# A graph attention kernel on eight cores: relu edges, class tiles split between ScalarE and VectorE, masks in two-operand operations

**Profile.** How to read it: one execution, slowest core, us unless ns; L and a number is a source line. 1 busy time by engine, 2 the same in 40 slices (tenths; PEclk the granted TensorE clock), 3 DMA queues, 4 the chain that set the end, 5 groups by cost and what they waited for, 6 DMA issues and landing times.

```text
span 1083.8 us, 31194 instructions; the slowest of 8 cores (1071.5 to 1083.8 us)
## 1 busy us (share of the span) xinstructions
PE 838.8 (77%) x12551; PEld 809.0 (75%) x12551; DVE 972.8 (90%) x1741; ACT 609.5 (56%) x471; POOL 503.1 (46%) x600
## 2 busy tenths in 40 slices
PE   2894776756774766687778887979889989999886
PEld 2673776756764766686778887979889989999776
DVE  6666999989998999999999999999999989984756
ACT  3668788755765666667555565746555565620001
POOL 0000000486058106701563848486775657485755
PEclk9965889987997998698989999999999999999999
DMA  9704999999999999999997999899999989831121
GB/s 284 237 14 130 332 339 345 332 322 339 343 323 343 325 344 315 347 332 337 316 331 214 338 307 347 299 322 334 320 319 269 351 265 335 291 147 47 46 84 50
DMA packets 50629, 298.53 MB, mean 275 GB/s; under 512 B 5878, under 2 KB 9014, under 8 KB 16822
## 3 DMA queue, kind: packets, MB, share of 16 engines
q1 hardware_dynamic: 50486, 296.54, 82.8%
HBM read 289.41 MB, written 7.11 MB: 274 GB/s over the span
## 4 chain that ended last, share of the span: by engine, by line
DVE 35%; DMA 27%; PE 14%; issue 10%; ACT 7%; POOL 4%; SPq 1%; DVEq 0%; POOLq 0%; ACTq 0%
DMA adjb<-adj 25%; DVE cmp L714 18%; DVE code L720 7%; ACT edge L443 5%; DVE m L730 5%; PE acc L860 3%; PE acc L862 3%; PE acc L882 2%; PE acc L880 2%; DMA w<-x 2%; PE acc L819 1%; ACT w L453 1%; DVE sums L697 1%; DVE sums L687 1%; PE acc L826 1%
## 5 line engine op out<-in xcount | busy, mean ns | idle before, releaser
L880 PE MATMUL acc<-w,m 128*128 128x132 f16 x4096 | 537.9, 229 | 198.0 <-DVE m L730 186.6
L443 ACT ACTIVATE edge<-adjb,small 128x2048 fp8e4<-128x2048 f32 x256 | 505.8, 2001 | 264.2 <-DMA adjb<-adj 217.4
L880 PEld LDWEIGHTS acc<-w,m 128*128 128x128 fp8e4 x4096 | 424.4, 104 | 211.4 <-issue 211.1
L882 PE MATMUL acc<-w,m 128*128 128x132 f16 x4096 | 538.2, 232 | 0.2 <-issue 0.2
L714 DVE TENSOR_SCALAR cmp<-f1row,nodes 128x512 uint8<-128x512 f32 (+1 forms) x768 | 477.8, 688 | 0.0
L882 PEld LDWEIGHTS acc<-w,m 128*128 128x128 fp8e4 x4096 | 413.9, 101 | 3.4 <-issue 3.4
L720 DVE TENSOR_TENSOR code<-edge,cmp 128x1024 uint32<-128x1024 uint32 x128 | 168.4, 1316 | 19.5 <-ACT edge L443 18.9
L961 POOL TENSOR_TENSOR sums<-sums,low 128x528 f32<-128x528 f32 (+1 forms) x12 | 33.2, 2770 | 312.0 <-ACT low L513 311.6
L860 PE MATMUL acc<-w,m 128*128 128x128 f16 x1360 | 156.7, 219 | 0.0
L862 PE MATMUL acc<-w,m 128*128 128x128 f16 x1360 | 156.7, 219 | 0.0
L860 PEld LDWEIGHTS acc<-w,m 128*128 128x128 fp8e4 x1360 | 133.2, 98 | 0.0
(11 more groups left out here) (143 smaller groups left out, 807.9 us busy)
## 6 DMA issues: line engine op xcount, KB each, us to landing
adjb<-adj SPq DMA_DIRECT2D x256, 1024.0 KB, 13.5
w<-x SPq DMA_DIRECT2D x7, 1024.0 KB, 8.7
mask_scratch<-pk SPq DMA_DIRECT2D x23, 256.0 KB, 15.7
pk<-mask_scratch SPq DMA_DIRECT2D x23, 256.0 KB, 2.9
f1row<-f_scratch SPq DMA_DIRECT2D x4, 512.0 KB, 8.8
f1row<-f_scratch SPq DMA_DIRECT2D x8, 256.0 KB, 9.5
w<-x SPq DMA_DIRECT2D x2, 512.0 KB, 4.7
xh<-x_own SPq DMA_DIRECT2D x8, 128.0 KB, 8.5
```

The lines of the kernel that those rows point to most:

```text
L443: act.activation(edge[:, c % 2, i % 2 * (CH // 2):(i % 2 + 1) * (CH // 2)].bitcast(F8), adjb[:, i % ADJ_SLOTS, :], ACT.Sigmoid, bias=step_ ...
L880: pe.matmul(acc[:, i, 0:2 * W], m1[:, c % 2, cs].bitcast(F8), w1[:, j, 0, :], start=first, stop=False, skip_group_check=True)
L882: last = pe.matmul(acc[:, i, 2 * W:4 * W], m2[:, c % 2, cs].bitcast(F8), w1[:, j, 1, :], start=False, stop=final, skip_group_check=True)
```

**Timings so far.**

- time, median of 3 runs: 1086.22 us (1084.93 to 1086.79)
- profiled execution, its own time: 1085.29 us
- its span on the slowest core (core 7); all cores: 1083.8 us; 1071.5 to 1083.8 us
- busy: PE, DVE, ACT, POOL: 838.8 (77%), 972.8 (90%), 609.5 (56%), 503.1 (46%) us
- DMA: 298.53 MB, mean 275 GB/s
- shares of the chain that ended last: DVE 35%, DMA 27%, PE 14%, issue 10%, ACT 7%, POOL 4%
- mean of one: compare L714, code L720, masks L728 and L730: 688, 1316, 790 and 788 ns
- row sums on TensorE, L826, in the stretch 20 to 112 us: 16 matmuls, 1132 ns each
- sums out of PSUM, ACT L528, 128x512: 600 ns

**Reference program.**

```python
def _layernorm(x, axis=-1, eps=1e-5):
    m = jnp.mean(x, axis=axis, keepdims=True)
    v = jnp.var(x, axis=axis, keepdims=True)
    return (x - m) / jnp.sqrt(v + eps)
...
    def _L0_gnn_ref(x, h0, a, temp, adj, l):
...
        Fdim = x.shape[1]
        feat_1 = x @ a[:Fdim]
        feat_2 = x @ a[Fdim:]
        e = jax.nn.leaky_relu(feat_1 + feat_2.T, ALPHA)
        att = jnp.where(adj > 0, e, NEG_INF)
        U = jax.nn.softmax(att, axis=1)
        P = 0.5 * U
        prop_u = U @ x
        rowsum = jnp.sum(U * P, axis=1)
        coe = jax.nn.sigmoid(temp)
        xi = x * rowsum[:, None]
        feat_odd = prop_u - xi
        feat_even = x + prop_u - xi
        feat = coe[2] * feat_odd + (1.0 - coe[2]) * feat_even
        sgn = jnp.sign(feat)
        mod = jnp.abs(feat)
        mod = jnp.where(mod > THRESH, mod - THRESH, 0.0)
        feat = mod * sgn
        pu = U @ feat
        feat_odd2 = feat - coe[3] * pu
        feat_even2 = pu + feat_odd2 * rowsum[:, None]
        feat_odd2 = coe[0] * feat_odd2 + (1.0 - coe[0]) * h0
        out = coe[1] * feat_even2 + (1.0 - coe[1]) * feat_odd2
        return out

    # --- layer 0 (adj_preln) ---
    h = jnp.maximum(_layernorm(x, axis=-1), 0.0)
    x = x + _L0_gnn_ref(h, L0_gnn_h0, L0_gnn_a, L0_gnn_temp, adj, 1)
    return x
```

**Change tried.**

- The edge byte is made by a relu with a scale of 2^100 (saturated to a byte) in place of the sigmoid. A chunk's masks are two operations of two tensors and a constant: m1 = cmp & bits & edge, m2 = (edge & bits) ^ m1. The tile `code` and the operation that made it are gone.
- ScalarE makes the compare bytes of the last tile of 4 in other blocks, and of the last 3 of 8 in own blocks, by relu with a bias; VectorE makes the others.
- The pack takes three operations in place of one.
- x has a place of its own for all 8 groups (in w2 and w1) and is loaded ahead of adj; adj has 6 slots, and ScalarE makes two halves' edges inside the opening.
- The square root and reciprocal of the normalization become a power of -0.5 on GpSimd; the row sum of h is added up on GpSimd, with one matmul at the end, in chunk 0.
- In a block's last chunk TensorE does the first half of the row tiles for all class tiles and then the second; ScalarE takes the first half's sums early.
- The masks of chunks 0 and 1 are made between the steps that prepare the values (`value`, `rest`).

```diff
-ADJ_SLOTS = 5
+ADJ_SLOTS = 6
+EARLY = ADJ_SLOTS + 4
...
+VALUE_TILES = [(0, 4), (4, 8)] + [(t, t + XG) for t in range(XG, T, XG)]
-CMP_BASE = 15.0
-M1_BITS, M2_BITS = 0x10101010, 0x08080808
-HOP1_M1, HOP1_M2 = 2.0 ** 10, 2.0 ** 11
+CLASS_SCALE = 2.0 ** 100
+MASK_BYTE = 8.0
+MASK_BITS = 0x08080808
+HOP1_M, HOP2_M = 2.0 ** 11, 2.0 ** 10
+ACT_K, ACT_K_B = 1, 3
...
+def act_compares(c):
+
+    return ACT_K * min(c, NCH2) + ACT_K_B * max(c - NCH2, 0)
+
+
+def act_share(c):
+
+    jts = chunk(c)[4]
+    return range(jts - (ACT_K if c < NCH2 else ACT_K_B), jts)
...
+        x_low = w2[:, :, :, :].rearrange("p t s f -> p (t s f)").bitcast(F32)
+        x_high = w1[:, :, :, :].rearrange("p t s f -> p (t s f)").bitcast(F32)
...
+            for g in range(2, NXG):
+                load_x(g)
-            for i in range(ADJ_SLOTS):
+            for i in range(4):
                 load_half(i)
-            for g in range(X_SLOTS, NXG):
-                sp.wait_ge(S["tr_done"], pairs_to(XG * (g - X_SLOTS + 1)))
-                sp.wait_ge(S["vdots_done"], dots_to(XG * (g - X_SLOTS + 1)))
-                sp.wait_ge(S["own_done"], g - X_SLOTS + 1)
-                load_x(g)
-                if g == X_SLOTS:
-                    sp.wait_ge(S["f1_sb"], 1)
-                    sp.dma_start(f1_dram[0:IT], f1t[0:IT]).then_inc(S["f1_out"], 16)
-                    sp.wait_ge(S["f1_out"], 16)
-                    load_f1row(0)
+            sp.wait_ge(S["f1_sb"], 1)
+            sp.dma_start(f1_dram[0:IT], f1t[0:IT]).then_inc(S["f1_out"], 16)
+            sp.wait_ge(S["f1_out"], 16)
+            load_f1row(0)
+            for i in range(4, EARLY):
+                load_half(i)
 
             sp.wait_ge(S["f1_sb"], 2)
             sp.dma_start(f1_dram[IT:T], f1t[IT:T]).then_inc(S["f1_out"], 16)
...
-            def step_edge(c):
+            def class_edge(c):
+                b, g, it, rows, jts = chunk(c)
+                if c == 0:
+                    act.wait_ge(S["f_first"], 3)
+                if c == 2:
+                    act.wait_ge(S["q_done"], 2)
+                if g == 0:
+                    act.wait_ge(f1row_in[b % 2], 16 * (b // 2 + 1))
                 if c >= 2:
-                    act.wait_ge(S["code_done"], c - 1)
-                for i in (2 * c, 2 * c + 1):
-                    act.wait_ge(adj_in[i % ADJ_SLOTS], 16 * (i // ADJ_SLOTS + 1))
-                    act.activation(edge[:, c % 2, i % 2 * (CH // 2):(i % 2 + 1) * (CH // 2)].bitcast(F8),
-                                   adjb[:, i % ADJ_SLOTS, :], ACT.Sigmoid, bias=step_bias, scale=STEP_SCALE,
-                                   saturate=False).then_inc(S["edge_done"], 1)
-
-            deviations(0)
+                    act.wait_ge(S["mask_done"], 2 * (c - 1))
+                for k in act_share(c):
+                    j = first_tile(c) + k
+                    act.activation(cmp[:, c % 2, k * rows:(k + 1) * rows], f1row[:, b % 2, 0:rows],
+                                   ACT.Relu, bias=big[:, j:j + 1], scale=CLASS_SCALE)\
+                        .then_inc(S["act_cmp_done"], 1)
+
+            def edge_half(i):
+                c = i // 2
+                act.wait_ge(adj_in[i % ADJ_SLOTS], 16 * (i // ADJ_SLOTS + 1))
+                act.activation(edge[:, c % 2, i % 2 * (CH // 2):(i % 2 + 1) * (CH // 2)],
+                               adjb[:, i % ADJ_SLOTS, :], ACT.Relu, scale=CLASS_SCALE).then_inc(S["edge_done"], 1)
+
             for g in range(NXG):
...
+                if g == 3:
+                    edge_half(0)
+                if g == 5:
+                    edge_half(1)
...
             for c in range(NCH1):
                 if c >= 2:
-                    step_edge(c)
+                    act.wait_ge(S["mask_done"], 2 * (c - 1))
+                    edge_half(2 * c)
+                    if c == block_end(b_out) + 1:
+                        take_sums(b_out, 1)
+                    edge_half(2 * c + 1)
+                if 2 <= c + 1 < NCH1:
+                    class_edge(c + 1)
+                if c == block_end(b_out):
+                    take_sums(b_out, 0)
 
                 if 2 <= c < CPB and c % CPX == 0:
-                    lower(c // CPX)
+                    lower(c // CPX + 1)
...
+            def compare(c, ks):
+                b, g, it, rows, jts = chunk(c)
+                for k in ks:
+                    if k in act_share(c):
+                        continue
+                    if g == 0 and k == 0:
+                        dve.wait_ge(f1row_in[b % 2], 16 * (b // 2 + 1))
+                    j = first_tile(c) + k
+                    dve.tensor_scalar(cmp[:, c % 2, k * rows:(k + 1) * rows], f1row[:, b % 2, 0:rows], thr[:, j:j + 1],
+                                      MASK_BYTE, ALU.is_gt, ALU.mult).then_inc(S["cmp_done"], 1)
+
+            def mask1(c):
+                dve.wait_ge(S["cmp_done"], compares(c + 1))
+                dve.wait_ge(S["act_cmp_done"], act_compares(c + 1))
+                dve.wait_ge(S["edge_done"], 2 * (c + 1))
+                if c >= 2:
+                    dve.wait_ge(S["mm_done"], c - 1)
+                dve.scalar_tensor_tensor(m1[:, c % 2, :].bitcast(U32), cmp[:, c % 2, :].bitcast(U32), MASK_BITS,
+                                         edge[:, c % 2, :].bitcast(U32), ALU.bitwise_and, ALU.bitwise_and)\
+                    .then_inc(S["mask_done"], 1)
+
+            def mask2(c):
+                dve.wait_ge(S["mask_done"], 2 * c + 1)
+                dve.scalar_tensor_tensor(m2[:, c % 2, :].bitcast(U32), edge[:, c % 2, :].bitcast(U32), MASK_BITS,
+                                         m1[:, c % 2, :].bitcast(U32), ALU.bitwise_and, ALU.bitwise_xor)\
+                    .then_inc(S["mask_done"], 1)
+
             chain = S["gm_chain"]
...
-            def encode(c):
-                dve.wait_ge(S["cmp_done"], compares(c + 1))
-                dve.wait_ge(S["edge_done"], 2 * (c + 1))
-                dve.tensor_tensor(code[:, c % 2, :].bitcast(U32), edge[:, c % 2, :].bitcast(U32),
-                                  cmp[:, c % 2, :].bitcast(U32), ALU.bitwise_and).then_inc(S["code_done"], 1)
-
-            def masks(c):
-                dve.wait_ge(S["code_done"], c + 1)
-                if c >= 2:
-                    dve.wait_ge(S["mm_done"], c - 1)
-                src = code[:, c % 2, :].bitcast(U32)
-                dve.tensor_scalar(m1[:, c % 2, :].bitcast(U32), src, M1_BITS, None, ALU.bitwise_and)\
-                    .then_inc(S["mask_done"], 1)
-                dve.tensor_scalar(m2[:, c % 2, :].bitcast(U32), src, M2_BITS, None, ALU.bitwise_and)\
-                    .then_inc(S["mask_done"], 1)
...
-                tiles_a, tiles_b = (code[:, c % 2, :].bitcast(U32).rearrange("p (b i x) -> p b i x", b=2, i=2)[:, :, i, :]
-                                    for i in range(2))
-                dve.scalar_tensor_tensor(pk[:, n % PK_SLOTS, :, :], tiles_b, 2, tiles_a, ALU.logical_shift_left,
-                                         ALU.bitwise_or).then_inc(S["pack_done"], 1)
+                dve.wait_ge(S["mask_done"], 2 * c + 2)
+                m1a, m1b, m2a, m2b = (m[:, c % 2, :].bitcast(U32).rearrange("p (b i x) -> p b i x", b=2, i=2)[:, :, i, :]
+                                      for m in (m1, m2) for i in range(2))
+                to = pk[:, n % PK_SLOTS, :, :]
+                dve.scalar_tensor_tensor(to, m2a, 1, m1a, ALU.logical_shift_left, ALU.bitwise_or)\
+                    .then_inc(S["pack_chain"], 1)
+                dve.wait_ge(S["pack_chain"], 2 * n + 1)
+                dve.scalar_tensor_tensor(to, m1b, 2, to, ALU.logical_shift_left, ALU.bitwise_or)\
+                    .then_inc(S["pack_chain"], 1)
+                dve.wait_ge(S["pack_chain"], 2 * n + 2)
+                dve.scalar_tensor_tensor(to, m2b, 3, to, ALU.logical_shift_left, ALU.bitwise_or)\
+                    .then_inc(S["pack_done"], 1)
...
+            value(0)
+            mask1(0)
+            rest(0)
+            value(1)
+            mask2(0)
+            dve.wait_ge(S["sum_done"], NXG)
+            dve.reduce_sum(h_mean[:, :], t1[:, :, :].rearrange("p t f -> p f t"), AX.X).then_inc(S["h_red"], 1)
+            rest(1)
+            compare(1, range(1))
+            dve.wait_ge(S["h_sum"], 1)
+            dve.tensor_scalar(h_mean[:, :], acc[:, 4, 0:FO], 1.0 / N, None, ALU.mult).then_inc(S["f_mean_done"], 1)
+            compare(1, range(1, JG))
+            mask1(1)
+            then(dve.tensor_scalar(rsum, f1, ngmax, 1.0 - ALPHA, ALU.subtract, ALU.mult), S["z_done"], 1)
+            dve.tensor_scalar(p, rsum, 0.0, None, ALU.min).then_inc(S["z_done"], 1)
+            dve.tensor_scalar(pp, rsum, -1.0, 0.0, ALU.mult, ALU.min).then_inc(S["z_done"], 1)
+            mask2(1)
+            dve.tensor_scalar(q2, q, HOP2_M, None, ALU.mult).then_inc(S["q2_done"], 1)
+            dve.tensor_scalar(q2p, qp, HOP2_M, None, ALU.mult).then_inc(S["q2_done"], 1)
+            value(2)
+
             b_out = 0
```

(150 more changed lines are left out.)

145 lines of the change are left out of this document (58 added, 87 removed).

**Forecast.** It took TensorE to bound the opening, VectorE and DMA the first 64 chunks, VectorE alone own blocks, and TensorE the last 100 us. Opening, other blocks and own blocks: 1086 - 20 - 17 - 43 = 1006 us, range 984 to 1036.

**After the run.** Run time went down by 2.5%.

The changed kernel takes 1057.73 us (median of 4 runs, 1056.39 to 1060.89) beside 1085.72 us before: a ratio of 0.9746, 95% interval 0.972 to 0.9771. That is 28 us faster, where 80 were forecast. The profiled execution took 1058.73 us, its span is 1057.2 us on core 0.

What follows compares the result with a forecast made beforehand.

Steps and rivals of the forecast that it cites:

- priced the DMA in own blocks at 6.2 us a chunk: Own blocks: the DMA needs 6.2 us a chunk, one of four engine times close together.
- allowed 0.25 us a chunk there for engines waiting for one another: Own blocks: four engines this close wait for one another, so a chunk was taken as 6.75 us, VectorE needing 6.5.
- opening 20 us earlier: Opening: row-sum matmuls leave TensorE, x no longer queues, and eight to ten halves are in early; 20 us earlier.
- earlier stream and sixth slot give 10 to 25 us more: Other blocks: VectorE falls to 5.2 us a chunk, DMA alone limits; with earlier stream and sixth slot, 17 us taken.
- its price of 6.1 to 6.26 us a chunk: Other blocks: the DMA alone limits, moving a chunk's 2.1 MB at 335 to 345 GB/s.
- Own blocks: forecast 43 us: Own blocks: a chunk falls from 7.43 to 6.75 us, 0.68 x 64 = 43 us.
- The way to the other side: Own blocks: ScalarE, in every chunk's chain, delays halves and slots; chunks reach 7.9 us, about 1092 us; slower 0.03.
- The last stage: End of the kernel: the last 100 us are TensorE's and stay, no gain.

**Why the prediction was wrong.**

The direction was right; the size was 80 us forecast and 28 measured. The step that failed is the cost of the DMA once VectorE is relieved: the forecast added 20 us for the opening and 17 for bytes moved ahead, where the DMA-limited stage behind it let through 9.9 us for both, and it priced the DMA in own blocks at 6.2 us a chunk, where it took 7.0. It also allowed 0.25 us a chunk there for engines waiting for one another, where 0.4 was measured.

- **The main cause.** The change took 65 us off what the engines need, and the stream of adjacency bytes let only 28 of them through. With every adjacency transfer from the eleventh on cut to half its bytes, the kernel before took 1069.8 us and the changed one 1005.1 us (one run each); with all bytes they take 1085.7 and 1057.7. In the changed kernel the DMA runs at a busy share of 1.00 and 334 GB/s in other blocks, as before the change (335), and freed VectorE time became waits: VectorE idles 56 us of 390 there for ScalarE's edge (12 before), and ScalarE 60 us for the DMA. (Half the bytes also mean less traffic while the engines work, so the 65 us may hold a little of that; this was not separated.) By the median core 23 us were left at the end of the span: 10 us up to the first own chunk, 12 us in own blocks and 2 us in the last stage.
- **The step "opening 20 us earlier" was right for the first mask and wrong for the time.** The first mask came 17 us earlier (98.0 to 81.3 us, median of cores). But what carries through a stage that the DMA limits is the number of bytes already moved, and those were 3.5 MB more by 130 us (26.4 to 29.9 MB), 10.5 us at 334 GB/s; the first own chunk began 9.9 us earlier. The rows of the opening show it, before and then after:

```profile
core 7: us, PE busy (x) PEld busy (x) DVE busy (x) ACT busy (x) POOL busy (x), PEclk, DMA share, GB/s
60.00:70.00 10.00, 7.82 (x38) 6.47 (x37) 7.68 (x40) 5.87 (x14) 1.23 (x2) 0.67 0.00 0
70.00:80.00 10.00, 10.00 (x43) 8.86 (x44) 3.91 (x24) 5.83 (x12) 0.61 (x1) 0.50 0.01 2
80.00:90.00 10.00, 8.80 (x34) 7.16 (x33) 1.31 (x7) 7.27 (x6) 0.00 (x0) 0.50 0.00 1
90.00:100.00 10.00, 1.41 (x2) 0.00 (x0) 9.24 (x28) 8.42 (x12) 0.00 (x0) 0.50 0.44 109
100.00:110.00 10.00, 4.90 (x57) 4.93 (x58) 10.00 (x15) 8.71 (x8) 0.00 (x0) 0.57 0.97 297
```

```profile
core 0: us, PE busy (x) PEld busy (x) DVE busy (x) ACT busy (x) POOL busy (x), PEclk, DMA share, GB/s
60.00:70.00 10.00, 9.86 (x48) 9.89 (x49) 8.37 (x41) 8.93 (x19) 3.62 (x3) 1.00 0.20 75
70.00:80.00 10.00, 6.39 (x30) 5.88 (x28) 4.94 (x22) 5.90 (x9) 3.69 (x4) 1.00 0.33 107
80.00:90.00 10.00, 4.02 (x34) 3.86 (x35) 9.70 (x25) 5.02 (x9) 0.00 (x0) 1.00 0.06 11
90.00:100.00 10.00, 6.70 (x99) 6.52 (x96) 9.26 (x25) 7.48 (x9) 0.00 (x0) 0.94 0.54 168
100.00:110.00 10.00, 5.41 (x64) 5.26 (x64) 6.06 (x16) 10.00 (x9) 0.00 (x0) 0.72 1.01 336
```

  Before, the stream is full again from 100 us. After, the slots fill early (75 and 107 GB/s from 60 to 80 us), the DMA then stands (11 GB/s from 80 to 90 us) until ScalarE turns to the next edge at 86.8 us, and the stream is full from 100 us too. The 17 us did not bring the full stream forward at all. With 5 slots again and no early edges the first mask came at the same time (81.7 us), 1.3 MB less had moved by 130 us, and chunk 64 began 5.7 us later: the time of the first mask alone does not decide it.
- **The step "earlier stream and sixth slot give 10 to 25 us more" counted the same thing twice.** The opening's 20 us and the bytes moved ahead are one gain in a stage that the DMA limits. Forecast for the begin of own blocks was 20 + 17 = 37 us earlier; measured were 9.9. At half the bytes, so with the DMA out of the way, it is 36.4, what the change gives the engines up to there; that this meets the 37 is chance, as the 17 had been worked out from the DMA's rate and the lead. The DMA was named as the limit of this stage, but its price of 6.1 to 6.26 us a chunk reached down to the 6.1 by a rate of up to 345 GB/s; the rate stayed at 334, and the chunk took 6.37 us, no less than the 6.29 of before. The Trainium skill, "DMA: Bandwidth & Descriptors", section "Specifications", gives about 358 GB/s as the limit of HBM for one core; the trace stays below that, at 334 with the 16 engines at a share of 1.00.
- **Own blocks: forecast 43 us, measured 12.** Of the 31 us between them 5 are the base: a chunk before was read as 7.43 us and takes 7.35 by the begins of the chunks. The other 26 are the changed chunk, taken as 6.75 us and measured as 7.16. The engines alone need 6.92 of it (measured with half the bytes), and the bytes add 0.24. The DMA had been put at 6.2 us, the price of the adjacency bytes alone at the rate of the other blocks. Own blocks also move packed masks, row scores and x and h0 rows: at 318 GB/s a chunk of 7.16 us moves 2.28 MB in place of 2.1, and at a share of 0.98 the DMA is busy 7.0 us of it. TensorE was put at 6.4 us as a mean, more in late blocks, and its busy time is 6.4 (346.8 us over 54.5 chunks); in the late own blocks it needs nearly all the time: with half the bytes it is busy 135.9 of 140 us from 760 to 900 us, 6.6 us of a chunk of 6.8. VectorE was put at 6.5 us. By the same kind of sum, of the means of single records, it comes to 5 x 0.63 + 1.33 + 1.32 + 2.2 x 23/64 = 6.6 us, but its busy time is 6.0 us a chunk (326.1 us over 54.5 chunks). ScalarE's is 5.8 (314.2 us), forecast 6.3. So the engine terms were met or lower and the DMA's was too low. And the 0.25 us that the forecast allowed for engines waiting for one another was too little: with half the bytes the busiest, TensorE, works 6.5 of the 6.92 us.
- **That ScalarE takes a share of the class tiles in own blocks pays, as forecast, and it decides the result.** With ScalarE making 1 class tile of 8 in place of 3, own chunks took 7.60 us and the kernel 1086.2 us, as much as before the change. By the means of its operations (three for a pack, of 0.70 to 0.76 us, where one took 0.68, and two mask operations of 1.33 for three of 1.36, 0.83 and 0.82) the new form costs VectorE 0.54 us more a chunk for the pack, and 0.36 less for the masks: by these means 0.2 us more together. Measured, it costs about as much as a whole compare: with 7 compares of its own and the new form VectorE was busy 7.3 us a chunk (343 of 360 us, at 7.60 us a chunk), as with 8 compares before. So in own blocks the gain comes from the class tiles that ScalarE takes, and not from the new masks.
- **The way to the other side** (ScalarE in every chunk's chain holds own chunks at 7.9 us) did not come about: they took 7.16. In own blocks of the changed kernel ScalarE waits for the DMA 54 us of 390 and is not full. Its price of about 1092 us was not worked out: 7.9 - 7.43 = 0.47 us in 64 chunks is 30 us more, which gives 1116 us with nothing gained ahead of own blocks and 1079 with the 20 and the 17 us kept.
- **The last stage** was forecast to stay and gained 1.6 us.

**What to carry to other kernels.**

When two things are full at once, as VectorE and the DMA were here (373 of 390 us and a share of 1.00), relieving one is worth only the distance to the other: before the change the other blocks took 6.29 us a chunk, and 6.03 with the transfers halved, so relieving VectorE could bring nothing there. Halving the bytes of a transfer while keeping all instructions measures in one run what the engines need, and is worth doing before an engine is relieved. And an opening that ends earlier helped the DMA-limited stage behind it by the bytes moved ahead (9.9 us, with 3.5 MB more) and not by the 17 us of the first mask, so look when the stream is full, not when the first result is ready.

**What the runs showed of the hardware.**

- TensorE's granted clock in the opening was 0.57 from 60 to 86 us before (1.2 GHz for most of it), and 1.00 (2.4 GHz) in the same stretch after. Before, the engine had row sums as float32 matmuls of 512 columns (16 records of 1.13 us each, from 30.7 to 90.4 us) among transposes and dots, and was busy 17.8 of 20 us from 60 to 80; after, 16.3 of 20. Which of the differences kept the clock up was not tried.
- A sum of the means of VectorE's records overstates what a chunk takes of it, as the records overlap: of the compares of 128x512 in own blocks, one begins 0.08 us before the end of the last (median), and 424 records of 0.616 us, 261 us, are 232.2 us busy before the change. So 8 x 0.616 + 1.36 + 0.83 + 0.82 + 0.24 = 8.2 us stood against 7.35 us a chunk before, and 6.6 us against a busy time of 6.0 after.
- Relu of 128x2048 from float32 to a byte takes ScalarE 1.91 us, the sigmoid to fp8 took 2.00; relu of 128x1024 takes 1.14, of 128x512 0.71, above the 0.6 that I had taken from the copy of the sums.
